# Attention by pairs of heads with keys on partitions, in a Flamingo-style block on Trainium2

## The chip, the cores and the metric

The program runs on the 8 cores of one Trainium2 chip. Each core handles one batch item; the cores exchange nothing. The time is device microseconds of the slowest core.

## What is computed

The block is a gated cross-attention with 16 heads, and then a gated mixture of experts (one shared and seven routed, two chosen per token). Only the attention is changed. Cut to it, for one batch item with 256 queries, 1601 context rows, model width 128 and head width 64:

```python
q = (layernorm(x) @ Wq + bq) / 8        # 256 x (16 heads x 64)
k = ctx @ Wk + bk                       # 1601 x (16 x 64)
v = ctx @ Wv + bv
probs = softmax(q_h @ k_h.T)            # per head: 256 x 1601
x = x + tanh(g_xattn) * (concat_h(probs @ v_h) @ Wo + bo)
x = x + tanh(g_ffn) * experts(layernorm(x))
```

All data are float32. A product that must keep float32 accuracy is made from operands split into a high and a low fp32r part, in three passes (high by high, and the two mixed products), by the helper `split3`.

## The kernel before

**Work and tiles.** Each core transposes its context once (`transpose_ctx`), splits it into `ctxT` (128 x 1602, high and low), and then runs head by head. Keys are never formed: for head n the query is multiplied by Wk (`queries_pair`, then `queries`, which contracts over 64 rows), so that `qT` has width 128, and `score_chunk` multiplies it with `ctxT`. The term that the key's bias adds is the same for all keys of a query; `q_dot_bk` and `exp_shift` put it in the exponent's shift.

**One head.** Queries stand on partitions. For each half of 128 queries (`qt`) there are four chunks of scores of 512, 290, 512 and 288 keys, in the four PSUM banks `S`, three passes each. VectorE takes the maximum of each chunk (`chunk_maximum`), then that of the row (`row_maximum`). ScalarE writes the exponentials to `probs` in two instructions per half and gets the row sums with them. TensorE transposes `probs` in 26 tiles of 128 x 128 (`transpose_probs`, two PSUM banks `T`), VectorE copies them to `probsT` (`copy_probs`), and `weighted_values` multiplies them with the values `vs`: 13 key tiles in plain float32, even key tiles into PSUM partitions 0 to 63 and odd ones into 64 to 127 of `PV`. A plain float32 matmul leaves two records in the trace. `project` multiplies with Wo, and `accumulate` adds the result, divided by the row sum, to `x1`.

**Order.** Each engine's program is written out by hand and waits on semaphores. The loop `for n in range(H)` puts the scores of head n between the transposes and products of head n-1. Values (`values`, from `v_tickets`) are formed two key tiles at a time for four heads ahead, in bank `QO`, which also serves queries and projections.

**Around it.** SyncE loads the experts' weights in the middle of the attention; GpSimd splits them. After the last `accumulate` come layernorm, routing and the eight experts, which the change leaves as they are but for the banks that they use.

## Time and profile before

| | |
|---|---|
| median of 3 runs | 277.38 us (277.07 to 278.21) |
| the profiled execution: own time | 278.07 us |
| its span on the slowest core, core 5 | 276.3 us |
| TensorE matmul busy | 265.1 us, 96% |
| VectorE busy | 204.4 us, 74% |
| ScalarE busy | 114.6 us, 41% |
| GpSimd busy | 60.7 us, 22% |

The span reaches from the core's first to its last instruction; the own time holds 1.77 us more. Matmuls are pipelined, so that a row of the timeline overlaps the next one; the pace of a group is the distance from its start to the start of the next group. A matmul's record in the trace goes on until its result has left the array.

### The profile page before, as it was taken

The page shows a single profiled execution, that of the slowest core. Times are in us where ns is not written, and L with a number is a line of the kernel's source. Part 1 is how long each engine was busy: PE and PEld are TensorE (multiplying, and loading weights), DVE is VectorE, ACT ScalarE, POOL GpSimd, SP SyncE. Part 2 cuts the span into 40 slices and gives each one's busy share as a digit, 9 for nine tenths or more (in the row PEclk, how much of TensorE's full clock was granted, in tenths as well). Part 3 has the DMA queues.
Part 4 walks back from the last instruction along what each step waited for, and adds up shares of the span by engine and source line. Part 5 has one row for each costly group of instructions (what it writes and reads, how often), then busy time and mean ns, then how long its engine had stood idle before and what let it go on. Part 6 is the DMA issues. An engine that isn't in the chain of part 4 may idle for free.

```text
span 276.3 us, 5056 instructions; the slowest of 8 cores (269.5 to 276.3 us)
## 1 busy us (share of the span) xinstructions
PE 265.1 (96%) x1835; PEld 214.1 (78%) x1835; DVE 204.4 (74%) x516; ACT 114.6 (41%) x252; POOL 60.7 (22%) x74
## 2 busy tenths in 40 slices
PE   6699999999999899999999999999999999989995
PEld 5498787878786678787878787878787777689994
DVE  2454996868796978686868786868687978539975
ACT  2316452444344334443443344434433443046762
POOL 4278800000099999700000000000000000010000
PEclk9858999999999999999999999999999999999998
DMA  4894000000334243000000000000000000000000
GB/s 103 203 214 80 1 1 2 0 4 0 84 92 139 82 137 98 2 0 2 0 0 4 0 2 0 1 2 0 2 0 1 2 0 2 0 2 0 4 0 19
DMA packets 11655, 8.89 MB, mean 32 GB/s; under 512 B 1566, under 2 KB 11120, under 8 KB 11632
## 3 DMA queue, kind: packets, MB, share of 16 engines
q1 hardware_dynamic: 11312, 8.44, 12.6%
q8 instruction: 15, 0.25, 0.4%
q10 hardware_dynamic: 320, 0.14, 0.3%
q14 instruction: 8, 0.07, 0.1%
HBM read 8.45 MB, written 0.13 MB: 31 GB/s over the span
## 4 chain that ended last, share of the span: by engine, by line
issue 47%; PE 29%; POOL 14%; DMA 4%; SPq 2%; ACT 2%; DVE 1%; POOLq 0%; DVEq 0%
PE S L940 7%; POOL w_spare L404 6%; POOL w_spare L401 4%; PE S L1220 4%; PE PV L1084 4%; DMA ctx_raw<-in_ctx 3%; PE T L1062 3%; PE QO L940 3%; PE T L1220 2%; PE PV L1252 2%; PE QO L1252 1%; POOL w_spare L402 1%; POOL w_spare L405 1%; POOL w_first L404 1%; DMA w_raw<-in_L_ffn_shared_down 1%
## 5 line engine op out<-in xcount | busy, mean ns | idle before, releaser
L940 PE MATMUL S<-ctxT,qT 128*128 128x512 f32 (+2 forms) x384 | 91.9, 369 | 0.1
L662 DVE TENSOR_REDUCE cmax<-S 128x1 f32<-128x512 f32 (+2 forms) x128 | 70.3, 569 | 26.5 <-PE S L940 24.7
L940 PEld LDWEIGHTS S<-ctxT,qT 128*128 128x128 f32 x384 | 62.8, 194 | 12.0 <-issue 5.0
L477 ACT ACTIVATE probs<-S,shift 128x802 f32<-128x802 f32 x64 | 58.9, 926 | 13.7 <-DVE shift L676 13.7
L1062 PE MATMUL T<-ident,probs 128*128 128x128 f32 (+1 forms) x406 | 63.1, 275 | 1.3 <-DVE probsT L657 1.2
L657 DVE COPY probsT<-T 128x512 f32<-128x512 f32 x94 | 62.3, 679 | 0.0
L1084 PE MATMUL PV<-probsT,vs 128*64 128x256 f32 (+1 forms) x416 | 56.9, 388 | 0.0
L1062 PEld LDWEIGHTS T<-ident,probs 128*128 128x128 f32 (+1 forms) x406 | 48.7, 140 | 8.9 <-DVE probsT L657 2.3
L1084 PEld LDWEIGHTS PV<-probsT,vs 128*64 128x64 f32 (+1 forms) x416 | 28.5, 136 | 16.5 <-issue 3.6
L463 ACT ACTIVATE vs<-QO 128x512 f32<-128x512 f32 (+1 forms) x25 | 14.1, 564 | 65.2 <-PE QO L940 65.2
L352 POOL TENSOR_TENSOR rstd<-var_eps,power 128x2 f32<-128x2 f32 x2 | 1.4, 706 | 129.7 <-DVE var_eps L584 129.7
L940 PE MATMUL QO<-wv_s,ctxT 128*128 128x256 f32 (+1 forms) x138 | 22.8, 299 | 0.0
L940 PEld LDWEIGHTS QO<-wv_s,ctxT 128*128 128x128 f32 (+1 forms) x138 | 18.2, 190 | 0.4 <-issue 0.4
L451 ACT ACTIVATE qT<-QO 128x256 fp32r<-128x256 f32 x15 | 5.8, 384 | 29.3 <-PE QO L940 29.3
L404 POOL TENSOR_TENSOR w_spare<-w_raw,w_spare 128x960 fp32r<-128x960 f32 x7 | 15.7, 2237 | 0.5
L697 DVE SCALAR_TENSOR_TENSOR x<-QO,rden,x 128x128 f32<-128x128 f32 x32 | 9.7, 345 | 8.0 <-PE QO L1094 8.0
L1094 PEld LDWEIGHTS QO<-wo,o_sb 128*128 128x128 f32 x64 | 8.3, 190 | 6.5 <-issue 6.5
L477 ACT ACTIVATION_READ_ACCUMULATOR probs<-S,shift 128x1 f32 x64 | 12.9, 201 | 0.0
L401 POOL TENSOR_TENSOR w_spare<-w_raw,ones 128x960 fp32r<-128x960 f32 x7 | 12.5, 1784 | 0.0
L1094 PE MATMUL QO<-wo,o_sb 128*128 128x128 f32 x64 | 11.3, 298 | 0.7 <-ACT o_sb L482 0.7
L401 POOL TENSOR_TENSOR w_first<-w_raw,ones 128x960 fp32r<-128x960 f32 x1 | 1.8, 1786 | 42.2 <-DMA w_raw<-in_L_ffn_shared_down 42.2
L610 DVE SCALAR_TENSOR_TENSOR qp<-QO,bcol,qp 128x256 fp32r<-128x256 f32 x8 | 3.9, 484 | 9.2 <-ACT qp L443 9.2
(159 smaller groups left out, 277.3 us busy)
## 6 DMA issues: line engine op xcount, KB each, us to landing
w_raw<-in_L_ffn_routed_gate SPq DMA_DIRECT2D x7, 176.0 KB, 2.3
w_raw<-in_L_ffn_routed_up SPq DMA_DIRECT2D x7, 176.0 KB, 2.4
wo<-in_L_xattn_Wo SPq DMA_DIRECT2D x2, 512.0 KB, 12.6
w_raw<-in_L_ffn_routed_down SPq DMA_DIRECT2D x14, 64.0 KB, 2.3
ctx_raw<-in_ctx SPq DMA_DIRECT2D x3, 256.0 KB, 8.4
wq_raw<-in_L_xattn_Wq SPq DMA_DIRECT2D x1, 448.0 KB, 9.1
probs<-in_L_xattn_bk SPq DMA_DIRECT2D x1, 448.0 KB, 10.6
wk_raw<-in_L_xattn_Wk SPq DMA_DIRECT2D x1, 448.0 KB, 10.0
```

Of the source, the lines that this page charges most:

```text
L401: pool.tensor_tensor(w[:, 0, full], w_raw[:, k, full], ones[:, 0:1].to_broadcast([P, 2 * HID + 2 * D]), ALU.mult)
L404: pool.tensor_tensor(w[:, 1, full], w_raw[:, k, full], w[:, 0, full].bitcast(F32), ALU.subtract)
L463: act.activation(vs[0:n, q % 2, t0:t0 + m, :, :].rearrange("p t a f -> p (t a f)"), bank[0:n, 0:m * QH * DH], ACT.Copy).then_inc(signal, 1)
L477: act.activation(probs[:, u % 3, at:at + w], S[:, 2 * part:2 * part + 2, :].rearrange("p c n -> p (c n)")[:, 0:w], ACT.Exp, bias=shift[:, ...
L657: dve.tensor_copy(probsT[:, n % 2, kt:kt + 4, qt * P:(qt + 1) * P], bank.rearrange("p (m q) -> p m q", m=4)).then_inc(signal, 1)
L662: dve.tensor_reduce(cmax[:, qt, c:c + 1], S[:, c, 0:CHUNKS[c][2]], AX.X, ALU.max).then_inc(chunk_max, 1)
L697: dve.scalar_tensor_tensor(x1[:, t, :], QO[:, t * D:(t + 1) * D], rden[:, n % 2, t:t + 1], x1[:, t, :], ALU.mult, ALU.add).then_inc(signal, 1)
L940: last = pe.matmul(o, stationary(s), moving(m), start=start and i == 0, stop=stop and i == 2)
L1062: last = pe.transpose(bank[0:w, i * P:(i + 1) * P], probs[:, (2 * n + qt) % 3, kt * P:kt * P + w], ident[:, :])
L1084: last = pe.matmul(PV[side * DH:(side + 1) * DH, 0:SQ], vs[0:w, q % 2, kt, a, :], probsT[0:w, n % 2, kt, :], start=(kt < 2), stop=(kt >= K ...
L1094: last = pe.matmul(QO[:, t * D:(t + 1) * D], o_sb[:, n % 2, t * P:(t + 1) * P], wo2[:, n, :], start=True, stop=True)
L1220: last = pe.matmul(o[0:n, :], expert(e)[:, s, part * HID + at:part * HID + at + n], xnT[:, m, :], start=(i == 0), stop=(i == 2))
```

## The change

Two heads (a pair j) are processed together; there are 8 pairs. Keys are now formed: `keys` makes the 128 rows of two heads' keys for a chunk of about 400 context rows in three passes, and ScalarE and VectorE split them into `kT`. Head 0 of a pair lies on partitions 0 to 63 and head 1 on 64 to 127, in `kT` and in `qT`. Every score matmul contracts over 64 rows; the two heads' matmuls stand next to each other in the program and use different halves of the array's rows and different PSUM banks.

The scores are computed twice. `maxima` computes them with queries on partitions, in one pass of the high parts, eight times two matmuls of about 400 keys per pair; VectorE reduces them. `transpose_maxima` turns the negated maxima into rows, and VectorE copies them to `mrow`. `scores` computes them with keys on partitions, in units of two key tiles (seven units per pair): first a matmul of ones with `mrow`, 512 wide, that puts the negated maximum of each query in the bank, and then three passes of 256 queries per key tile and head. So `probs` comes out of ScalarE as `weighted_values` needs it, and the transposes and copies of probabilities go. Since keys lie on partitions, the row sums can't come with the exponentials: GpSimd adds up the units (`add_probabilities`), and `sum_probabilities` contracts the sum with ones.

PSUM is now a ring of five banks `R` (scores, maxima), a ring of two banks `W` (queries, keys, values, sums, projections, transposed maxima) and `PV`. Maxima, queries, keys and values of the next pair or quad are put between the units. The experts' weights are split by ScalarE and VectorE in pairs 2 to 5.

```diff
+CHUNKS = [(0, 402, 402), (402, 402, 402), (804, 400, 400), (1204, SKE - 1204, SK - 1204)]
+UNITS = [(2 * u, 2) for u in range(6)] + [(KT - 1, 1)]
+RING = 4
+NR_BANKS, NW_BANKS = 5, 2
+MAX_IN = {1: (0,), 2: (1, 2), 3: (3, 4), 4: (5, 6), 5: (7,)}
+EXPERT_IN = {(j, u): 2 * (j - 2) + (u == 5) for j in range(2, 6) for u in (3, 5)}
...
+        def maxima(j, i):
+            c, qt = i // QT, i % QT
+            at, n, _ = CHUNKS[c]
+            banks = [r_for(("M", j, i, h)) for h in range(2)]
+            pe.wait_ge(q_hi, j + 1)
+            pe.wait_ge(k_hi, NC * j + c + 1)
+            for h in range(2):
+                rows = half_rows(h)
+                pe.matmul(banks[h][:, 0:n], qT[rows, j % 2, 0, qt * P:(qt + 1) * P], kT[rows, j % 2, 0, at:at + n],
+                          start=True, stop=True).then_inc(row_done[h], 1)
...
+            for h in range(2):
+                rows = half_rows(h)
+                pe.matmul(banks[h][0:w, 0:m * SQ], ones_r[rows, 0:w], mrow[rows, j % 2, 0:m * SQ], start=True, stop=False, skip_group_check=True)
+            for i in range(m):
+                at = (t0 + i) * P
+                for s, r in PASSES:
+                    for h in range(2):
+                        rows = half_rows(h)
+                        last = pe.matmul(banks[h][0:w, i * SQ:(i + 1) * SQ], kT[rows, j % 2, s, at:at + w], qT[rows, j % 2, r, :],
+                                         start=False, stop=(s, r) == PASSES[-1], skip_group_check=True)
...
+        def r_for(key):
+            i = R_AT[key]
+            if i >= NR_BANKS:
+                pe.wait_ge(*freed_by(R_ORDER[i - NR_BANKS]))
+            return r_bank(key)
...
+        for j in range(NP):
+            for u in range(NU):
+                scores(j, u)
+                if j + 1 < NP:
+                    for i in MAX_IN.get(u, ()):
+                        maxima(j + 1, i)
+                if u:
+                    weighted_values(j, u - 1)
+                elif j:
+                    weighted_values(j - 1, NU - 1)
+                if j + 1 < NP:
+                    if u == 0:
+                        queries(j + 1)
+                        keys(j + 1, 0)
+                        keys(j + 1, 1)
+                    if u in (1, 2):
+                        keys(j + 1, u + 1)
+                if u == 2 and j:
+                    sum_probabilities(j - 1)
+                    project(j - 1)
+                if value_group(j, u):
+                    values(*value_group(j, u))
+                if u == NU - 1 and j + 1 < NP:
+                    transpose_maxima(j + 1)
```

TensorE before, a stretch in the middle of one head: `S` are scores, `T` transposed probabilities, `QO` a group of values.

```order
L940 MATMUL S<-ctxT,qT 128x512 [waits exp_done]
L940 MATMUL S<-ctxT,qT 128x512 x2
L940 MATMUL S<-ctxT,qT 128x290 x3
L1062 MATMUL T<-ident,probs 65x128 [waits exp_done,t_free]
L1062 MATMUL T<-ident,probs 65x128
L940 MATMUL QO<-wv_s,ctxT 128x256 [waits wv_split,v_copied,qo_free]
L940 MATMUL QO<-wv_s,ctxT 128x256 x5
```

TensorE after, unit 4 of a middle pair: L967 is the row of maxima, L973 the twelve score matmuls, L945 the maxima of the next pair, L991 the products with the values, L880 a group of values.

```order
L967 MATMUL R<-mrow,ones_r 128x512 [waits max_done,exp_done]
L967 MATMUL R<-mrow,ones_r 128x512
L973 MATMUL R<-qT,kT 128x256 x12
L945 MATMUL R<-kT,qT 128x400 [waits q_hi,k_hi,max_done]
L945 MATMUL R<-kT,qT 128x400
L945 MATMUL R<-kT,qT 128x398 [waits q_hi,k_hi,exp_done,max_done]
L945 MATMUL R<-kT,qT 128x398
L991 MATMUL PV<-probs,vs 64x256 [waits v_copied,exp_done]
L991 MATMUL PV<-probs,vs 64x256 x3
L880 MATMUL W<-wv_s,ctxT 128x256 [waits wv_split,acc_done]
L880 MATMUL W<-wv_s,ctxT 128x256 x5
```

The second pair of maxima of a unit now waits for an exponential (`exp_done`): with five banks, the bank of its second head is the one that this unit's own first scores fill.

TensorE after, from the end of a pair to the second group of the next pair's keys:

```order
L952 MATMUL W<-ident,nmax 128x128 [waits neg_max,v_copied]
L952 MATMUL W<-ident,nmax 128x128
L967 MATMUL R<-mrow,ones_r 128x512 [waits k_lo,m_row,q_lo,zeros,max_done,exp_done]
L967 MATMUL R<-mrow,ones_r 128x512
L973 MATMUL R<-qT,kT 128x256 x12
L991 MATMUL PV<-probs,vs 64x256 [waits v_copied,exp_done]
L991 MATMUL PV<-probs,vs 64x256
L880 MATMUL W<-xnT,wq_s 128x256 [waits wq_split,v_copied]
L880 MATMUL W<-xnT,wq_s 128x256 x2
L880 MATMUL W<-ctxT,wk_s 128x402 [waits wk_split,m_row]
L880 MATMUL W<-ctxT,wk_s 128x402 x2
L880 MATMUL W<-ctxT,wk_s 128x402 [waits wk_split,q_lo]
```

The first scores now stand right behind the transposes of the maxima and wait for the copy of them (`m_row`); the second group of keys waits for the query's split (`q_lo`), since `W` has two banks.

ScalarE after, at the same place:

```order
L473 ACTIVATE probs<-R 128x512 [waits den_added,row_done0,pv_done1,pv_done0]
L473 ACTIVATE probs<-R 128x512 [waits row_done1]
L478 ACTIVATE o_sb<-PV 128x512 [waits pv_done1,pv_done0]
L448 ACTIVATE qT<-W,bcol 128x256 [waits q_ps]
L453 ACTIVATE kT<-W,bcol 128x402 [waits k_ps] x2
```

Two exponentials and the copy of the last pair's output stand ahead of the query's split there.

## Rows read from the trace of the kernel before

**Rows 1.** Span and granted clock of the slowest core.

```profile
core 5: 276.3 us, clock 0.979
```

**Rows 2.** Busy time by stage: length, engines (count), PEclk, DMA share, GB/s.

```profile
0.00:28.69 28.69, 23.26 (x118) 20.09 (x118) 13.29 (x38) 10.57 (x24) 16.47 (x34) 0.82 0.70 144
28.69:233.50 204.81, 203.52 (x1404) 158.52 (x1402) 161.77 (x388) 83.81 (x182) 43.49 (x40) 1.00 0.08 22
...
241.54:276.30 34.76, 30.92 (x259) 29.84 (x256) 25.05 (x80) 19.04 (x44) 0.70 (x1) 0.98 0.02 5
```

**Rows 3.** Timeline of TensorE over one head: start, us, engine, line, what.

```profile
155.43 0.98 PE L940 MATMUL S<-ctxT,qT 128*128 128x512 f32 x3
...
159.00 0.95 PE L940 MATMUL QO<-wv_s,ctxT 128*128 128x256 f32 x6
159.88 1.08 PE L1084 MATMUL PV<-probsT,vs 128*64 128x256 f32 x8
160.89 0.71 PE L1094 MATMUL QO<-wo,o_sb 128*128 128x128 f32 x4
161.44 0.60 PE L1062 MATMUL T<-ident,probs 128*128 128x128 f32 x4
...
165.56 0.62 PE L940 MATMUL QO<-qp,wkT 64*128 64x256 f32 x3
166.11 0.66 PE L1062 MATMUL T<-ident,probs 128*128 128x128 f32 x4
166.70 1.95 PE L1084 MATMUL PV<-probsT,vs 128*64 128x256 f32 x16
168.57 0.61 PE L940 MATMUL QO<-xnT,wq_s 128*128 128x256 f32 x3
169.12 0.65 PE L1084 MATMUL PV<-probsT,vs 65*64 65x256 f32 x2
169.69 0.98 PE L940 MATMUL S<-ctxT,qT 128*128 128x512 f32 x3
```

**Rows 4.** Pieces of the chain that ended last: start, us, what.

```profile
51.01 1.09 PE S L940 x6
...
264.60 2.06 PE S L1220 x18
```

**Rows 5.** Timeline: the transposes that keep TensorE warm after attention.

```profile
240.73 2.78 PE L1105 MATMUL S<-ident 128*128 128x128 f32 x24
```

**Rows 6.** Groups by shape: busy us, mean ns of one, idle before.

```profile
L657 DVE COPY probsT<-T 128x512 f32<-128x512 f32 x94 | 62.3, 679 | 0.0
...
L662 DVE TENSOR_REDUCE cmax<-S 128x1 f32<-128x512 f32 x64 | 44.0, 687 | 25.3 <-PE S L940 24.7
...
L940 PE MATMUL QO<-wv_s,ctxT 128*128 128x256 f32 x126 | 20.4, 298 | 0.0
...
L404 POOL TENSOR_TENSOR w_spare<-w_raw,w_spare 128x960 fp32r<-128x960 f32 x7 | 15.7, 2237 | 0.5
L662 DVE TENSOR_REDUCE cmax<-S 128x1 f32<-128x290 f32 x32 | 14.5, 453 | 1.0
...
L463 ACT ACTIVATE vs<-QO 128x512 f32<-128x512 f32 x21 | 12.6, 598 | 53.8 <-PE QO L940 53.8
...
L558 ACT ACTIVATE hs<-hid 128x512 fp32r<-128x512 f32 x8 | 5.0, 628 | 3.8 <-DVE hid L873 3.8
...
L610 DVE SCALAR_TENSOR_TENSOR qp<-QO,bcol,qp 128x256 fp32r<-128x256 f32 x8 | 3.9, 484 | 9.2 <-ACT qp L443 9.2
L443 ACT ACTIVATE qp<-QO,bcol 128x256 fp32r<-128x256 f32 x8 | 3.8, 474 | 10.9 <-PE QO L940 10.9
```

**Rows 7.** Timeline of ScalarE: two instructions back to back.

```profile
159.98 0.60 ACT L463 ACTIVATE vs<-QO 128x512 f32<-128x512 f32 x1 [4.06 <-PE QO L940]
160.48 0.92 ACT L477 ACTIVATE probs<-S,shift 128x802 f32<-128x802 f32 x1
```

**Rows 8.** Timeline at the start: transposes of the context's second group.

```profile
11.73 0.84 PE L971 MATMUL T<-ident,ctx_raw 128*128 128x128 f32 x4 [1.21 <-DMA ctx_raw<-in_ctx]
```

More of the change, by code:

```diff
@@ L1010, in value_products, with values @@
+        def values(q, g):
+            bank = w_for(("V", q, g))
+            pe.wait_ge(wv_split, 2 if q else 1)
             t0, m = V_GROUPS[g]
@@ new lines, in weighted_values @@
+        def weighted_values(j, u):
+            U, q = NU * j + u, j // 2
+            t0, m = UNITS[u]
+            w = KLAST if t0 == KT - 1 else P
+            pe.wait_ge(exp_done, 2 * U + 2)
+            pe.wait_ge(v_copied, V_AT[(q, u)] + 1)
+            if u == 0 and j:
+                pe.wait_ge(o_copied, j)
+            for h in range(2):
+                a = 2 * (j % 2) + h
+                for i in range(m):
+                    kt, side = t0 + i, (t0 + i + h) % 2
+                    last = pe.matmul(PV[side * DH:(side + 1) * DH, h * SQ:(h + 1) * SQ], vs[0:w, q % 2, kt, a, :],
+                                     probs[0:w, U % RING, h, i * SQ:(i + 1) * SQ], start=(u == 0 and h == 0), stop=(kt >= KT - 2),
+                                     skip_group_check=True)
+                    if h == 1 or m == 1:
+                        last.then_inc(pv_done[side], 1)
@@ L1092, in project, with sum_probabilities @@
+        def sum_probabilities(j):
+            bank = w_for(("den", j))
+            pe.wait_ge(den_ready, j + 1)
+            for i in range(2 * QT):
+                h, t = i // QT, i % QT
+                last = pe.matmul(bank[:, 2 * i:2 * i + 2], den[:, j % 2, h, t * P:(t + 1) * P], ones[:, 0:2], start=True, stop=True)
+            last.then_inc(den_ps, 1)
+        def project(j):
+            bank = w_for(("o", j))
+            pe.wait_ge(o_copied, j + 1)
             pe.wait_ge(wo_loaded, 32)
-            for t in range(QT):
-                last = pe.matmul(QO[:, t * D:(t + 1) * D], o_sb[:, n % 2, t * P:(t + 1) * P], wo2[:, n, :], start=True, stop=True)
@@ L1095, in project @@
[L1095 removed]
+            for i in range(2 * QT):
+                h = i // QT
+                last = pe.matmul(bank[:, i * D:(i + 1) * D], o_sb[:, j % 2, i * P:(i + 1) * P], wo2[:, 2 * j + h, :], start=True, stop=True)
+            last.then_inc(o_ps, 1)
         def sum_crow():
[L1098 removed]
+            bank = w_for("crow")
             pe.wait_ge(bvw_ready, 1)
[L1100 removed]
+            pe.matmul(bank[:, 0:D], ones[:, :], bvw[:, 0, :], start=True, stop=True).then_inc(crow_ps, 1)
@@ L1187, in _ @@
-        for g in (3, 4, *DRAIN):
-            transpose_probs(H - 1, g)
-        project(H - 2)
-        for g in range(4):
-            weighted_values(H - 1, g)
-        project(H - 1)
+        keys(0, 2)
+        maxima(0, 2)
+        maxima(0, 3)
+        transpose_ctx(3)
+        keys(0, 3)
+        maxima(0, 4)
+        values(0, 0)
+        maxima(0, 5)
+        values(0, 1)
+        maxima(0, 6)
+        values(0, 2)
+        maxima(0, 7)
+        values(0, 3)
+        values(0, 4)
+        values(0, 5)
```

1060 lines of the change are left out of this document (438 added, 622 removed).

## The prediction

> **What bounds the kernel now.** I read the spans first: core 5 is slowest with 276.3 us [rows 1]. Then the busy times by stage [rows 2]: in the 204.8 us from 28.69 to 233.50 TensorE is busy 203.5, VectorE 161.8, ScalarE 83.8, GpSimd 43.5, at a granted clock of 1.00. So the attention costs what TensorE's program costs, and the timeline of TensorE gives that: one head runs from 155.43 to 169.69, 14.26 us [rows 3], two heads 28.5. The start takes 28.7 us and everything after attention 34.8 [rows 2]. The question is what TensorE's program costs for a pair of heads after the change, waits included.
>
> **Prices from the rows.** A pass of 256 columns costs 0.115 us (18 in 2.06) [rows 4]. Six score matmuls with 3 x 512 + 3 x 290 = 2406 columns take 1.09 us [rows 4], 0.453 ns per column: 0.18 for 400, 0.23 for 512. A matmul of 128 columns that loads 128 columns of weights costs 0.109 (24 records in 2.78 less 0.28 for the last one's end) [rows 5]. The float32 products with the values go by column halves: 8 records from 159.88 to 160.89 are 1.01 us, 16 from 166.70 to 168.57 are 1.87 [rows 3]. So 8 more records cost 0.86, or 0.215 for two of 256 float32 columns that run side by side, and a group pays 0.15 on top. `project` is 4 records in 0.55 [rows 3]. Three passes of 256 should be 0.345, yet the group of 64-row matmuls (165.56 to 166.11) and the queries' group behind the values' products (168.57 to 169.12) take 0.55 each [rows 3]: changing the kind of matmul costs about 0.2. As a test, the list gives a head of before 4.36 (scores) + 2.83 (26 transposes) + 3.45 (products) + 1.67 (two groups of values) + 3 x 0.55 = 13.96, against 14.26 seen: 2% are missing, and I add them below.
>
> **What goes.** Per pair, 52 transposes (5.7 us) and the old scores (8.7 us), the two `queries` (1.1 us) and VectorE's copies of `probsT`, 0.68 each [rows 6].
>
> **What comes, if the two row halves run side by side.** No row of before has two row halves at once. The nearest are the column halves: 2 x 256 float32 columns in 0.215 us, where one 128-column record of `project` takes 0.14. Below, a pair of 256-column row-half matmuls could cost one pass (0.115), above, two (0.23). I take 0.115 for two, since the other axis of the array shows full overlap. Per full pair of heads:
> - scores: six units of 0.23 (maximum row) + 6 x 0.115 + 0.1 for the change of kind (half of 0.2, as the values ahead are fp32r too; bounds 0 and 0.2) = 1.02, and 0.56 for the last unit: 6.7
> - maxima: 8 x 0.18 = 1.4
> - products with the values: 6 x 1.01 + 0.58 = 6.6
> - values: 19.5 passes and 3.5 changes of kind: 2.9
> - query and keys: 0.55 + 0.54 + 0.54 + 0.74 + 0.74 = 3.1
> - row sums 8 x 0.109, plus 0.1; `project` 2 x 0.55; transposed maxima 0.22: 2.3
>
> That is 23.0, with the missing 2% 23.5 us of work, 5 us less than the 28.5 now.
>
> **What TensorE waits for.** A matmul's result is out 0.28 us after its start (the mean of its record is 298 ns, the first of a group being longer) [rows 6]. The values' group ends at 159.95 [rows 3] and ScalarE starts on it at 159.98 [rows 7]; I take 0.04 to 0.05 for a signal. A wait ahead of a load of weights exposes its 0.1 us. ScalarE needs 0.60 for 512 elements, 0.50 when the next follows at once (159.98 to 160.48) [rows 7].
> - The fifth bank. In units 2, 3 and 4 the second pair of maxima needs the bank of the same unit's first scores. From the last score matmul: 0.28 + 0.04 + 0.60 + 0.05 + 0.1 = 1.07, less its own 0.12 and the first pair of maxima (0.18): 0.75 us, three times: 2.3.
> - The maxima's row, the wait that takes the transposes' place: nothing is queued between `transpose_maxima` and the next pair's scores, and all of TensorE's program stands behind them. 0.28 + 0.04 + 0.68 (VectorE, 512 elements) [rows 6] + 0.05 = 1.05.
> - The second group of keys, with bank `W`: counted from the end of the first unit's scores, ScalarE starts at 0.2, does two exponentials and the output's copy (3 x 0.50), then the query at 1.7 (0.474), VectorE its low part (0.484) [rows 6], so TensorE goes on at 2.8. Till then it has 0.58 + 0.55 + 0.54 = 1.7 of work: 1.1.
> - `project` needs the bank of the fourth group of keys: 0.2 + 0.6 + 0.65 + 0.15 (400 elements lie between the rows of 256 and 512), less the row sums (1.0): 0.6.
>
> Together 5.0 us. Bounds: 0 if all are covered, 5.0 if none is; the order rows show nothing queued between producer and waiter in the first two, so I take 5.0. In pairs 2 to 5 the experts' high parts (two times 512 elements at 0.628, rows 6, some 1.1 us) stand ahead of unit 4's exponentials (0.6 late), and their low parts ahead of the maxima's copy (0.7 late): 1.3 more.
>
> A full pair is thus 23.5 + 5.0 = 28.5, in pairs 2 to 5 29.8: what the transposes cost comes back as waits. The other engines stay below that: VectorE 16 maxima of 400 (between 0.453 and 0.687) [rows 6] and some 6 us of rest, 15; ScalarE 14 exponentials, keys, values and copy, 13; GpSimd five sums of 1024 at 2.33 ns (2237 ns for 960) [rows 6] and two of 512, 14. They cost nothing while TensorE needs 28.5; without that cover GpSimd's 14.4 would be first.
>
> **The sum.** Start: `maxima` of pair 0 stand ahead of the first exponential, on VectorE in the order in which the context comes. From the second group's transposes at 11.73 [rows 8]: high and low parts, keys, their high and low parts, to 16.2; four maxima, 18.2; the same chain for group 3, 21.2, four maxima, 23.2; group 4, 25.6; eight maxima, 29.6; row maxima, transposes and copy, 31.3. Pair 0 has no row sums, projection and old products: 24.8. Pair 1 28.7, pairs 2 to 5 4 x 29.8 = 119.2, pair 6 without values 25.6, pair 7 with scores, products and projection alone 15.6: 213.9. Last sums, fold, row sums and `accumulate` 4.3, the rest 34.8. 31.3 + 213.9 + 4.3 + 34.8 = 284.3 against 276.3. The own time of the profiled execution lies 1.77 above its span, the median 0.69 below that own time: 285.4.
>
> The Trainium skill, TensorEngine Tiling (Array Packing), Key Properties, speaks against the change: changing the tiling mode drains TensorE. The program changes it three times per unit, 21 times per pair; before it was some 16 times (three groups of products and one of 64-row matmuls per head, in and out). The trace agrees as far as the 0.2 and 0.15 us above go; by the page alone, with each drain at the 0.2 of these rows, the sum would gain 0.1 us for each of 56 units, 5.6 us.
>
> **Rivals.**
> - *The waits are covered* (faster). The mechanism is the fifth-bank wait: 0.75 us in 21 places, 15.8 us. It would be gone if TensorE had 0.75 us of other work there or the exponential ended so much earlier; 269.6. It decides when the waits and work together fall by 8 us, 1.15 per pair. For it: ScalarE is 41% busy. Against: the order puts the wait before that work.
> - *The weights of the two halves load one after the other.* 0.109 for each load makes 0.218 for each pair of passes: 39 x 0.103 = 4.0 and 0.3 for the maxima per full pair, 34 in all: 319. Against: column halves show no such thing, but they load 64 columns each, and 2 x 0.055 hides under 0.215.
> - *The row halves don't overlap at all*: 39 x 0.115 + 1.5 + 1.4, less 0.5 of waits, 6.9 per pair, 6.0 in the last: 54; 340.
>
> On the second, the Trainium skill, TensorE: Matmul & The Clock Gate, LDWEIGHTS, says that a load takes its number of columns at 1.2 GHz and that fewer rows save nothing. The rows' 0.109 for 128 columns agrees. Its Part 3 says that matmuls of different row groups start some 4 ns apart; no run here shows that.
>
> **Chances.** The forecast 0.62, its own range 278 to 296 from 0.1 us per unit of unknown switching, half of the q and `project` waits, and 2% of work. Waits covered 0.22, loads in turn 0.07, no overlap 0.09. The range from 266 to 320 leaves out the last rival and a little below. A measurement tells a change of over 0.5% (1.4 us): faster 0.24, same 0.06, slower 0.70.
>
> **What the profile will show.** If I am right: score rows (L973) at a pace of 12 in 0.7 us, TensorE idle about 5 us per pair, before L945 until ScalarE's exponentials, before L967 until VectorE's copy, before L880 until `qT`'s low part; no L1062; GpSimd busy half of the attention and waited for by none; scores starting at 31. It is wrong if L973's pace is 12 in 1.3, if idle time before L945 is below 0.3 us a time, or if ScalarE's exponentials wait for GpSimd's sums.

## The result and the profile after

The changed kernel takes 316.28 us (314.54 to 316.59), the kernel before on the same chip 277.79 us (277.07 to 278.27): 1.1375 times as long [1.1324, 1.1426]. The forecast was 285.4 us. The direction was right; the rise is 38.5 us and not 8, and the time lies outside the forecast's own range of 278 to 296. In some executions of any kernel the cores of one die take longer at a lower clock: the ratios compare executions without that, and where a profiled one has it (those of e4 and e14 below), the rows are from another core.

The page's first lines after the change (span; busy time, share of the span, instructions) and its row of the clock, in tenths of full speed over 40 slices:

```profile
span 312.7 us, 5376 instructions; the slowest of 8 cores (309.1 to 312.7 us)
PE 258.1 (83%) x2003; PEld 190.3 (61%) x2003; DVE 171.0 (55%) x356; ACT 130.8 (42%) x258; POOL 126.9 (41%) x92
PEclk9956999999999999599968998799959999979999
```

TensorE is no longer busy throughout (83%), and its clock falls to about half again and again. The stages of core 0, cut where the first scores (L967) of each pair start: start, pairs 0 to 6, then pair 7 with what follows it, then from the second layer norm's transposes to the end. The columns are those of [rows 2], with the stretch's length behind its bounds:

```profile
0.00:34.99 34.99, 24.84 (x109) 18.62 (x110) 16.29 (x36) 10.59 (x20) 15.97 (x33) 0.80 0.44 103
34.99:61.82 26.83, 23.09 (x198) 15.94 (x198) 12.20 (x24) 12.65 (x25) 13.83 (x7) 1.00 0.00 1
61.82:90.83 29.01, 24.66 (x210) 17.13 (x211) 14.60 (x32) 11.86 (x23) 19.92 (x13) 1.00 0.14 35
90.83:123.78 32.95, 25.71 (x217) 18.22 (x218) 19.50 (x34) 14.62 (x28) 16.74 (x12) 1.00 0.08 21
123.78:158.40 34.62, 27.40 (x208) 18.86 (x209) 19.75 (x34) 14.13 (x27) 15.08 (x8) 0.90 0.12 32
158.40:193.40 35.00, 28.62 (x217) 20.17 (x218) 19.50 (x34) 14.94 (x28) 14.83 (x8) 0.90 0.12 32
193.40:227.93 34.53, 27.29 (x208) 18.82 (x209) 19.78 (x34) 14.13 (x27) 15.08 (x8) 0.90 0.06 16
227.93:256.26 28.33, 24.82 (x194) 16.87 (x194) 13.81 (x30) 10.61 (x20) 12.60 (x7) 0.89 0.00 1
256.26:280.17 23.91, 22.79 (x205) 17.61 (x205) 11.84 (x26) 8.25 (x16) 2.86 (x3) 0.93 0.01 2
280.17:312.70 32.53, 28.91 (x242) 28.03 (x240) 23.70 (x73) 19.05 (x44) 0.00 (x0) 1.00 0.02 5
```

Against the forecast's terms: start +3.7, pair 0 +2.0, pair 1 +0.3, pairs 2 to 5 137.1 against 119.2 (+17.9), pair 6 +2.7, all behind it 56.4 against 54.7 (+1.7). These are 28.3 us, and the span exceeds its forecast by 28.4; the other 2.5 of the 30.9 us lie between the span and the median. Nearly two thirds of the miss in the span are in the four pairs that split experts' weights.

**What the forecast named is there.** TensorE's timeline in pair 0 (start, us, engine, line, what, and in brackets the idle time ahead with its releaser):

```profile
38.33 0.81 PE L880 MATMUL W<-ctxT,wk_s 128*128 128x402 f32 x3 [1.03 <-DVE qT L593]
39.07 0.50 PE L967 MATMUL R<-mrow,ones_r 64*128 64x512 f32 x2
39.40 0.87 PE L973 MATMUL R<-qT,kT 64*128 64x256 f32 x12
40.11 0.34 PE L945 MATMUL R<-kT,qT 64*128 64x402 f32 x2
...
44.07 0.45 PE L945 MATMUL R<-kT,qT 64*128 64x402 f32 x2 [0.55 <-issue]
```

Twelve score matmuls on half the rows take 0.71 us from the first start to the next group's (39.40 to 40.11): two at once, 0.118 a pair; the forecast said 12 in 0.7. The second group of keys waits 1.03 (forecast 1.1), the second pair of maxima 0.55 (forecast 0.75). The table of waits adds them up (total us, times, longest):

```profile
PE R L967 <- DVE mrow L618: 13.7, 7, 3.1
PE R L945 <- DVE cmax L606: 9.5, 15, 0.6
...
PE R L945 <- issue: 5.1, 6, 1.0
PE R L967 <- DVE cmax L606: 5.0, 4, 1.2
```

The maxima's row was to cost 1.05 us a time; 13.7 us in seven waits is twice that, and the longest is 3.1. The wait of the second maxima is there 21 times (9.5 + 5.1 us, 0.7 a time, forecast 0.75), that of `project` (L1011) six times, 3.4 us in all, 0.6 a time as forecast. L967 waiting for the maxima (`cmax`) is a wait that the forecast did not have.

**What it did not name.** The timelines of pair 3, first VectorE, then GpSimd, then TensorE:

```profile
146.27 1.16 DVE L653 TENSOR_TENSOR w_spare<-w_raw,w_spare 128x960 fp32r<-128x960 f32 x1 [2.61 <-ACT w_spare L486]
147.35 2.46 DVE L654 TENSOR_TENSOR w_spare<-w_raw,w_spare 96x128 fp32r<-96x128 f32 x1
149.73 3.14 DVE L606 TENSOR_REDUCE cmax<-R 128x1 f32<-128x400 f32 x6
...
154.87 1.41 DVE L653 TENSOR_TENSOR w_spare<-w_raw,w_spare 128x960 fp32r<-128x960 f32 x1 [1.74 <-ACT w_spare L486]
156.20 1.34 DVE L654 TENSOR_TENSOR w_spare<-w_raw,w_spare 96x128 fp32r<-96x128 f32 x1
157.47 0.68 DVE L618 CAST mrow<-W 128x512 fp32r<-128x512 f32 x1
```

```profile
147.28 2.37 POOL L387 TENSOR_TENSOR den<-den,probs 128x1024 f32<-128x1024 f32 x1 [2.28 <-ACT probs L473]
...
155.46 1.94 POOL L390 TENSOR_TENSOR den<-den,probs 65x512 f32<-65x512 f32 x1 [0.19 <-ACT probs L473]
```

```profile
150.43 0.50 PE L967 MATMUL R<-mrow,ones_r 64*128 64x512 f32 x2 [1.24 <-DVE cmax L606]
...
154.88 0.44 PE L952 MATMUL W<-ident,nmax 128*128 128x128 f32 x2
158.40 0.50 PE L967 MATMUL R<-mrow,ones_r 64*128 64x512 f32 x2 [3.08 <-DVE mrow L618]
```

L654 subtracts 128 columns and takes 2.46 us, where L653 ahead of it does 960 columns in 1.16. It starts 0.07 us after GpSimd's sum and ends (149.81) when that ends (149.65). The maxima behind it run as a block of six, late, and TensorE waits 1.24 us for them. At the second split VectorE's queue stands 1.74 us until ScalarE's high part is there; then come 1.41 and 1.34 us of split, again beside a sum of GpSimd, and only then the copy of the maxima's row, whose transposes had begun at 154.88. The forecast put that copy at 0.7 us late; the wait is 3.08 us instead of 1.05, so 2.0 late.

A row of the trace of before already looks like this: a sum of two columns (L680) that took 0.97 us while GpSimd ran three sums between 30.18 and 32.82. The same line takes 0.15 us at 157.06, the first row here (VectorE twice, then GpSimd):

```profile
157.06 0.15 DVE L680 TENSOR_TENSOR dsum<-den 128x2 f32<-128x2 f32 x1
30.52 0.97 DVE L680 TENSOR_TENSOR dsum<-den 128x2 f32<-128x2 f32 x1
```

```profile
30.18 2.64 POOL L390 TENSOR_TENSOR wv_raw<-wv_raw 128x512 f32<-128x512 f32 x3
```

Behind the long waits the clock falls. On core 0 the wait of 2.26 us ahead of pair 3 ends at 123.78, and 1.2 us later this stretch begins:

```profile
124.94:131.76 6.82, 6.74 (x33) 4.53 (x32) 1.75 (x3) 3.56 (x7) 0.00 (x0) 0.50 0.16 45
```

Its granted clock is 0.50, 1.2 GHz. On every core TensorE waits 2.3 us ahead of pairs 3 and 5 and 3.1 us ahead of pairs 4 and 6. Taken over the eight cores, each of the 16 waits of 3.1 us comes with such a stretch, but only 11 of the 16 waits of 2.3 us do. Core 5 keeps its clock at 1.00 in pair 3 and takes 32.57 us for it (123.74 to 156.31), where core 0 takes 34.62 for the same program: the half clock costs 2.05 us.

### The profile page after: what moved, and what is told of

Same layout as the page of the kernel before. It is cut to its first block, busy times and chain, and to the rows that moved or that the text cites. A ratio compares the mean times of both kernels' runs of the same rounds, so it can differ in the third digit from the quotient of the medians.

```text
span 312.7 us, 5376 instructions; the slowest of 8 cores (309.1 to 312.7 us)
## 1 busy us (share of the span) xinstructions
PE 258.1 (83%) x2003; PEld 190.3 (61%) x2003; DVE 171.0 (55%) x356; ACT 130.8 (42%) x258; POOL 126.9 (41%) x92
## 4 chain that ended last, share of the span: by engine, by line
PE 64%; DVE 18%; ACT 8%; issue 4%; POOL 3%; DMA 1%; ACTq 0%; DVEq 0%
PE W L880 14%; PE PV L991 13%; PE R L973 11%; PE R L967 7%; PE R L1119 5%; PE R L945 4%; DVE cmax L606 4%; DVE w_spare L654 4%; PE W L1011 3%; POOL den L387 3%; DVE w_spare L653 3%; ACT probs L473 2%; PE PV L1022 2%; DVE kT L599 2%; ACT kT L453 2%
## 5 line engine op out<-in xcount | busy, mean ns | idle before, releaser
L387 POOL TENSOR_TENSOR den<-den,probs 128x1024 f32<-128x1024 f32 x28 | 66.4, 2370 | 64.2 <-ACT probs L473 64.0
L473 ACT ACTIVATE probs<-R 128x512 f32<-128x512 f32 (+1 forms) x112 | 57.2, 562 | 77.9 <-PE R L973 77.8
L606 DVE TENSOR_REDUCE cmax<-R 128x1 f32<-128x402 f32 (+2 forms) x128 | 66.7, 568 | 15.5 <-PE R L945 14.4
L991 PE MATMUL PV<-probs,vs 128*64 128x256 f32 (+1 forms) x416 | 58.9, 402 | 0.1
L973 PE MATMUL R<-qT,kT 64*128 64x256 f32 (+1 forms) x624 | 48.7, 288 | 0.0
L973 PEld LDWEIGHTS R<-qT,kT 64*128 64x128 f32 (+1 forms) x624 | 47.2, 193 | 2.0
L967 PE MATMUL R<-mrow,ones_r 64*128 64x512 f32 (+1 forms) x112 | 27.9, 492 | 18.6 <-DVE mrow L618 13.7
L599 DVE SCALAR_TENSOR_TENSOR kT<-W,bcol,kT 128x402 fp32r<-128x402 f32 (+2 forms) x32 | 20.3, 634 | 34.7 <-ACT kT L453 34.6
L880 PE MATMUL W<-ctxT,wk_s 128*128 128x402 f32 (+2 forms) x96 | 31.0, 441 | 9.7 <-DVE ctxT L588 6.5
L945 PE MATMUL R<-kT,qT 64*128 64x402 f32 (+2 forms) x128 | 25.7, 397 | 14.5 <-DVE cmax L606 9.5
L991 PEld LDWEIGHTS PV<-probs,vs 128*64 128x64 f32 (+1 forms) x416 | 25.3, 138 | 17.6 <-issue 6.5
L880 PEld LDWEIGHTS W<-ctxT,wk_s 128*128 128x128 f32 x96 | 19.4, 234 | 19.1 <-issue 12.6
L967 PEld LDWEIGHTS R<-mrow,ones_r 64*128 64x128 f32 (+1 forms) x112 | 10.8, 184 | 31.6 <-issue 27.3
L880 PE MATMUL W<-wv_s,ctxT 128*128 128x256 f32 (+1 forms) x156 | 26.8, 309 | 0.5 <-ACT vs L459 0.5
L880 PEld LDWEIGHTS W<-wv_s,ctxT 128*128 128x128 f32 (+1 forms) x156 | 21.0, 195 | 10.0 <-issue 9.2
L945 PEld LDWEIGHTS R<-kT,qT 64*128 64x128 f32 x128 | 13.1, 193 | 21.3 <-issue 13.3
L593 DVE SCALAR_TENSOR_TENSOR qT<-W,bcol,qT 128x256 fp32r<-128x256 f32 x8 | 3.9, 484 | 28.4 <-ACT qT L448 28.4
L653 DVE TENSOR_TENSOR w_spare<-w_raw,w_spare 128x960 fp32r<-128x960 f32 x7 | 8.6, 1233 | 16.0 <-ACT w_spare L486 16.0
```

Of the source, the lines that this page charges most:

```text
L387: pool.tensor_tensor(den[:, j % 2], den[:, j % 2], probs[:, U % RING], ALU.add).then_inc(den_added, 1)
L473: act.activation(probs[0:n, U % RING, h, 0:m * SQ], r_bank(("S", j, u, h))[0:n, 0:m * SQ], ACT.Exp).then_inc(exp_done, 1)
L599: dve.scalar_tensor_tensor(kT[:, j % 2, 1, at:at + n], w_bank(("K", j, c))[:, 0:n], bcol[:, BK + j:BK + j + 1], kT[:, j % 2, 0, at:at + n] ...
L606: dve.tensor_reduce(cmax[:, j % 2, qt, h, c:c + 1], r_bank(("M", j, i, h))[:, 0:CHUNKS[c][2]], AX.X, ALU.max).then_inc(max_done, 1)
L653: dve.tensor_tensor(w[:, 1, full], w_raw[:, k, full], w[:, 0, full].bitcast(F32), ALU.subtract)
L880: last = pe.matmul(o, stationary(s), moving(m), start=start and i == 0, stop=stop and i == 2)
```

## The experiments

The theory: the forecast's model of TensorE holds, and what it missed is the experts' split. There VectorE loses time in two ways: it stands still beside GpSimd's sums, and its queue is held until ScalarE's part is done; the clock then falls behind the waits. Rival 1: ScalarE's time for the split, ahead of the exponentials, is the cost. Rival 2: VectorE is behind as a whole, and any wait removed comes back. Rival 3: the row halves overlap less than they seem to.

Medians in us, and ratios to the kernel before in the runs of the same chip (its median there lies between 277.70 and 278.94, so that differences between rows of different chips are good to about 1 us):

| kernel | time | ratio, 95% interval |
|---|---|---|
| changed | 316.28 | 1.1375 [1.1324, 1.1426] |
| e1_no_sums | 304.42 | 1.0901 [1.0841, 1.0961] |
| e2_pool_split | 297.45 | 1.0665 [1.0627, 1.0703] |
| e3_maxima_later | 311.34 | 1.1153 [1.1107, 1.1198] |
| e4_heads_in_turn | 342.05 | 1.2199 [1.2105, 1.2293] |
| e5_rows_early | 313.96 | 1.126 [1.1195, 1.1324] |
| e6_keys_spread | 312.58 | 1.1188 [1.1122, 1.1253] |
| e7_four | 266.09 | 0.9532 [0.9494, 0.957] |
| e8_six | 254.38 | 0.9118 [0.9082, 0.9153] |
| e9_start | 310.20 | 1.1172 [1.1115, 1.123] |
| e10_hold_clock | 311.33 | 1.1201 [1.1161, 1.1242] |
| e11_low_parts | 298.13 | 1.0735 [1.0695, 1.0775] |
| e12_split_back | 291.76 | 1.0506 [1.0419, 1.0592] |
| e13_copy_first | 270.36 | 0.971 [0.9662, 0.9759] |
| e14_tight_no_sums | 263.60 | 0.9449 [0.9416, 0.9483] |

**Without GpSimd's long sums** (e1). The row sums are left out: the sums run over 2 columns instead of 1024 or 512.

```diff
-pool.tensor_tensor(den[:, j % 2], den[:, j % 2], probs[:, U % RING], ALU.add)
+pool.tensor_tensor(den[:, j % 2, :, 0:2], den[:, j % 2, :, 0:2], probs[:, U % RING, :, 0:2], ALU.add)
```

> GpSimd's sums of probabilities are cut to two columns per head (the row sums are left out; every signal stays). Theory A, contention: in pairs 2 to 5 VectorE's second split instruction (two inputs from SBUF) stands still while GpSimd's sum runs (2.46 us instead of 0.3), the maxima's row comes late, TensorE idles over 2 us and its clock then halves for 6.8 us. Then without the sums that instruction is back at 0.3 us, the granted clock stays at 1.0 after the start, pairs 2 to 5 fall from 33 to 35 us to about 30.5, and the time falls by about 15 us to 301. Theory B, queueing: the splits cost only by standing ahead of others in ScalarE's and VectorE's programs; then pairs 2 to 5 stay at 33 or more and the time changes by under 3 us.

304.42 us, 11.9 less (expected 15). Pairs 2 to 5 take 123.0 us instead of 137.1 (core 4), as expected; the clock, though, does not stay up: two stretches at half clock remain, behind waits of 1.75 us ahead of pairs 4 and 6. L654's group in the changed kernel, and in e1, where it is L655 (busy us, mean ns | idle ahead):

```profile
L654 DVE TENSOR_TENSOR w_spare<-w_raw,w_spare 96x128 fp32r<-96x128 f32 x7 | 12.7, 1821 | 0.0
```

```profile
L655 DVE TENSOR_TENSOR w_spare<-w_raw,w_spare 96x128 fp32r<-96x128 f32 x7 | 2.0, 281 | 0.0
```

The same instruction takes 281 ns without GpSimd's long sums and 1821 ns with them. The Trainium skill, SBUF — State Buffer, Who interferes with whom, states it: a VectorE instruction with two inputs in SBUF contends with a GpSimd instruction that reads SBUF, the one that gets the shared port pair holds it for its whole length, and the order of issue decides. The two groups agree, and so does the end of L654 together with the sum above. VectorE's maxima have one input, in PSUM, and those of 402 columns take 571 ns on average in both kernels.

**The split on GpSimd** (e2), between its sums, as GpSimd alone did it before the change [rows 6, L404]; and **only the low part there** (e11), the high part staying with ScalarE.

```diff
-                if (j, u) in EXPERT_IN:
-                    expert_hi(EXPERT_IN[(j, u)])
...
-                if (j, u) in EXPERT_IN:
-                    expert_lo(EXPERT_IN[(j, u)])
...
                 add_probabilities(j, u)
+                if (j, u) in EXPERT_IN:
+                    split_expert(EXPERT_IN[(j, u)])
```

> Undoes one part: the experts' weights are split by GpSimd again, between its sums (after units 2 and 4 of pairs 2 to 5). Theories A and B both expect pairs 2 to 5 at the 29 us of pair 1, no half clock in the attention, and some 23 us less: 293. Theory C, that TensorE's own work in the later pairs costs more than I priced: no more than 5 us less. If the sums become late for ScalarE's ring of four units, pairs 2 to 5 stay above 31.

> Only the low part of the experts' split moves from VectorE to GpSimd, behind its sums of units 3 and 5; the high part stays with ScalarE. Theory (what costs is VectorE's instruction on 96x128 that stands still for 2.4 us beside GpSimd's sum, and the maxima behind it): most of what e2_pool_split gained comes with this edit alone, 300 us (296 to 304). Rival (ScalarE's 1.2 us, ahead of the exponentials of the next unit, is as much of it): 308 us (305 to 312).

297.45 us, 18.8 less (expected 23); with the low part alone 298.13, 18.2 less. So VectorE's part is nearly all of it, and rival 1 falls. No clock drop is left in pairs 2 to 5, in either: the granted clock is 1.00 over them. The four pairs one below the other (core 4 of e1, core 1 of e11, core 6 of e2; 137.10 in the changed kernel):

```profile
93.58:216.61 123.03, 103.11 (x850) 72.14 (x851) 65.04 (x136) 57.06 (x110) 7.39 (x28) 0.97 0.10 28
91.56:210.56 119.00, 100.17 (x852) 70.11 (x852) 55.29 (x120) 56.91 (x110) 76.64 (x46) 1.00 0.12 30
93.70:211.28 117.58, 100.14 (x850) 70.09 (x851) 58.23 (x120) 49.12 (x94) 93.54 (x63) 1.00 0.11 29
```

Of the 19.5 us that the split costs there, 14.1 go with GpSimd's sums (with the half clock that follows from the standstill), 4.0 more with the low part's move off VectorE, and 1.4 are left for ScalarE. The total of e2 falls short of its expectation because its start takes 37.8 us on the profiled core and its last stretch has a lower clock (see e10).

**Each of the named waits by itself.** e3 puts a unit's second pair of maxima behind the weighted values, e5 the transposes of the maxima right behind the last unit's scores, e6 the second group of keys into unit 1.

```diff
+                rest = MAX_IN.get(u, ()) if j + 1 < NP else ()
+                for i in rest[:1]:
+                    maxima(j + 1, i)
...
                     weighted_values(j - 1, NU - 1)
+                for i in rest[1:]:
+                    maxima(j + 1, i)
```

```diff
                 scores(j, u)
+                if u == NU - 1 and j + 1 < NP:
+                    transpose_maxima(j + 1)
```

```diff
                         keys(j + 1, 0)
+                    if u == 1:
                         keys(j + 1, 1)
+                        keys(j + 1, 2)
```

> One part alone: the second pair of maxima in units 2, 3 and 4 is put behind the products with the values, so that the wait for the fifth bank has 1 us of other work in front of it. If the wait is real, 21 waits of 0.55 to 1.0 us go: 12 to 14 us less, 303. If it only moves (the next unit's scores or VectorE's maxima are then late), under 4 us less.

> The transposes of the next pair's maxima are issued right behind the last unit's scores, ahead of the weighted values of unit 5 and of the values, so that VectorE's copy of the row (L618 in the trace of after) can run beside some 1.9 us of TensorE's work. Theory (the wait ahead of L967 is a copy that starts too late): the idle time of 0.98 us in the pairs without a split goes, 7 times about 1.0 us, so 309 us (305 to 313). In pairs 2 to 5 VectorE is late for another reason, the wait there shrinks by no more than 1 us. Rival (the transposes wait as long for the last maximum instead): the idle time moves from L967 to L952 and the time stays at 316 (314 to 318).

> The second key group of the next pair is moved from unit 0 to unit 1, ahead of the third. Theory (L880 of the second group waits because two banks are shared by query and keys and VectorE still reads the query's): the idle of 1.03 us ahead of it goes, 7 times, so 309 us (306 to 313); the L880 groups of unit 1 may then wait for each other for up to 0.5 us, which would leave 312. Rival (VectorE as a whole is behind at this place, so that whatever comes next waits): 316 (314 to 318).

In pairs 0 and 1 each gives what its wait was: e3 24.9 and 26.9 us against 26.8 and 29.0 (1.9 and 2.1, forecast 2.3), e6 25.8 and 27.9 (1.1, forecast 1.1), e5 25.9 and 28.0 (0.9 and 1.0, forecast 1.05). In pairs 2 to 5 little of it is left: 137.07 us in e5, 136.68 in e3 and 135.22 in e6, against 137.10. In e5 TensorE's idle time stays as it was (27.8 against 28.1 us), since the row waits for the split; there rival 2 holds. In e3 the twelve waits ahead of L945 go (9.0 us), but 4.0 us come back ahead of L967, whose four waits for the maxima grow from 5.0 to 9.0 us, and the clock takes the rest (e3, core 7):

```profile
86.86:223.54 136.68, 113.89 (x851) 79.22 (x851) 78.06 (x136) 57.63 (x110) 61.12 (x33) 0.87 0.09 25
```

Idle time falls by 5.3 us (28.1 to 22.8), and busy time grows by 4.9 (109.0 to 113.9) for the same matmuls, at a clock of 0.87 instead of 0.92. So the totals came out at 311.3 for e3 (expected 303), 314.0 for e5 (expected 309) and 312.6 for e6 (expected 309).

**Heads in turn** (e4): all matmuls of head 0 of a unit, then all of head 1.

```diff
-            for i in range(m):
-                at = (t0 + i) * P
-                for s, r in PASSES:
-                    for h in range(2):
+            for h in range(2):
...
+                for i in range(m):
+                    at = (t0 + i) * P
+                    for s, r in PASSES:
```

> The same score matmuls, but all of head 0's of a unit before all of head 1's, so that neighbours in the program use the same half of the rows. If the halves run side by side only when they alternate, a unit's scores go from 1.05 us to about 1.9, 6 us per pair, less 0.3 us per wait for the exponentials: 355 to 362. If the order is indifferent, because the two halves queue apart, no change.

```profile
39.82 0.49 PE L967 MATMUL R<-mrow,ones_r 64*128 64x512 f32 x1
40.15 0.51 PE L971 MATMUL R<-qT,kT 64*128 64x256 f32 x3
40.39 0.50 PE L967 MATMUL R<-mrow,ones_r 64*128 64x512 f32 x1
40.50 0.74 PE L971 MATMUL R<-qT,kT 64*128 64x256 f32 x6
```

Head 1's first matmul starts at 40.39, 0.24 us after the first three of head 0 and amid them: the two halves run side by side even when the program names them one after the other, only not over the whole length. A unit's scores, of which this is the first half, take 1.15 us until head 0's and 1.6 us until head 1's maxima start, instead of 1.04 for both, and pair 0 takes 28.1 us against 26.8. At 342.05 us neither of the two expected outcomes came, as the halves overlap in part. That they overlap, rival 3's question, is settled by the pace of 12 in 0.71; e4 shows that the interleaving of heads is worth 1.3 us in a pair with slack, and more where clock and waits join in (pairs 2 to 5 take 149.1 us at a clock of 0.89 against 137.1 at 0.92).

**The clock by itself** (e10). Idle transposes of the unit matrix ahead of the first scores of a pair, where TensorE waits anyway.

```diff
+HOLD = (0, 7, 7, 18, 24, 24, 24, 7)
...
+                if j:
+                    for _ in range(HOLD[j]):
+                        pe.transpose(banks[0][:, 0:P], ident[:, :], ident[:, :])
                 pe.wait_ge(q_lo, j + 1)
```

> The changed kernel with idle transposes of the unit matrix ahead of the first scores of pairs 1 to 7 (7, 7, 18, 24, 24, 24, 7 of them, 0.116 us each, into a bank that the scores then overwrite), where TensorE otherwise waits for the maxima's row; nothing else is changed. Theory (the stretches of 6.8 us at half clock in pairs 2 to 5 are started by the idle of 2.3 to 3.1 us ahead of the first scores, and each costs 2 us): the four stretches go, the waits stay, so 308 us (304 to 312). Rival (the clock falls for another reason, or the half clock only uses up time that TensorE would wait anyway): 316 (315 to 318).

Pair 3 in e10 (core 1), then the end of it:

```profile
125.42:158.03 32.61, 27.12 (x233) 19.57 (x234) 19.79 (x34) 13.82 (x27) 15.13 (x8) 1.00 0.13 34
274.30:309.40 35.10, 31.48 (x242) 30.70 (x240) 23.85 (x72) 19.35 (x44) 0.00 (x0) 0.85 0.02 5
```

Pairs 3 to 6 take 32.6, 33.2, 32.6 and 26.5 us at full clock against 34.6, 35.0, 34.5 and 28.3: 1.8 to 2.0 us for each stretch of 6.8 us at the lower level, 7.5 together. The time falls by 5.0 only (expected 8): after attention this run has a clock of 0.85 and needs 35.1 us where the changed kernel had 32.5 at 1.00. The same stands in the profiles of e2 and e3 on all cores and of e1, e9, e11 and e12 on some, so that differences of totals between these and the other kernels hold up to 2.6 us that the edit did not make in the attention.

**The start by itself** (e9): all transposes of the context and VectorE's part of them ahead of the first maxima, the values between the maxima.

```diff
         keys(0, 0)
         transpose_ctx(1)
+        transpose_ctx(2)
         keys(0, 1)
-        maxima(0, 0)
-        maxima(0, 1)
-        transpose_ctx(2)
+        transpose_ctx(3)
         keys(0, 2)
```

> The changed kernel with the new start alone (all of the context transposed ahead of the first maxima, the values between them). Theory (the start of 35.0 us is a chain in which each group of keys waits for VectorE to finish the maxima before it, 1.50, 2.65 and 2.35 us of idle, and the clock at half from 15.7 to 29.4 follows from that): scores begin at 28 as in e8_six (27.9), 7 us earlier, so 309 us (306 to 311). Rival (the gain of the start is lost again in the stalls of pairs 2 to 5, or needs the other edits): 313 to 316.

The first scores begin at 27.0 instead of 35.0 us, and the time is 310.20. So the chain that the theory names made the late start. Of the 8 us, 2.2 go again in pair 0 (29.0 us at a clock of 0.88) and 2.6 behind attention, where the clock is 0.85 on this core and the stretch takes 35.1 us.

**All together** (e7: e2, e3, e5, e6; e8: also e9's start, and `project` one unit later).

```diff
-        jobs += [("den", j - 1), ("o", j - 1)]
+        jobs.append(("den", j - 1))
+    if u == 3 and j:
+        jobs.append(("o", j - 1))
```

> Four edits together: both parts of an expert's weights are split by GpSimd between its sums (as in e2_pool_split), the second maximum of a unit behind the weighted values (as in e3_maxima_later), the maxima's transposes early, the second key group in unit 1. Theory (each wait is separate, and VectorE's standstill beside GpSimd is what kept e3_maxima_later from gaining in pairs 2 to 5): 297.5 less 2.1 x 7 for the maxima, 1.0 x 7 for the row, 1.0 x 7 for the keys, so 269 us (265 to 277); pairs 2 to 5 take 25 to 26 us each, as pair 0 does. Rival (VectorE is behind as a whole, so a wait removed comes back at the next one): the gains of e2 and e3 alone, 283 us (279 to 290).

> e7_four and two edits more: in the start all transposes of the context and VectorE's part of them come ahead of the first maxima, with the values' products between the maxima; and a pair's output product moves from unit 2 to unit 3, behind one more group of scores. Theory: the start of 37.8 us in e2_pool_split has 10 us of idle time and of half clock; with the context first the scores begin at 29 to 31, so 7 us less, and 0.56 us less in each of seven pairs, from e7_four's 269: 258 us (253 to 268), which is below the kernel before by 4 to 9%. Rival (the start is bound by the loads of the context and by GpSimd's split of the weights, with the clock low for want of work): start at 36 or later, 265 us (261 to 272).

266.09 and 254.38 us, both inside the expected ranges: 4.7% and 8.8% below the kernel before. With the split gone from VectorE the waits don't come back, and rival 2 falls outside the split. Stretches of e8 (core 3), pair 3 and pair 4:

```profile
101.12:124.91 23.79, 23.79 (x209) 16.86 (x209) 14.85 (x30) 12.43 (x24) 22.65 (x16) 1.00 0.17 47
124.91:149.94 25.03, 25.03 (x220) 18.11 (x218) 14.17 (x30) 12.04 (x23) 24.37 (x16) 1.00 0.16 45
```

TensorE has no idle time in a pair and needs 23.8 and 25.0 us, which is the work that the forecast put at 23.5 on average. GpSimd is busy 22.7 and 24.4 of it, so it is close to binding; no run tried that.

**The split given back** (e12: e8 with ScalarE and VectorE splitting as in the changed kernel), and two kernels that take its parts away: e13 with VectorE's second split behind the copy of the maxima's row, e14 with GpSimd's sums cut to two columns (row sums left out). The edit of e13 against e12:

```diff
-                if (j, u) in EXPERT_IN:
+                if (j, u) in EXPERT_IN and u == 3:
                     expert_lo(EXPERT_IN[(j, u)])
                 if u == NU - 1 and j + 1 < NP:
                     maximum_rows(j + 1)
+                    if (j, 5) in EXPERT_IN:
+                        expert_lo(EXPERT_IN[(j, 5)])
```

> e8_six with the split of the experts' weights given back to ScalarE and VectorE, as the changed kernel has it. Theory (the standstill delays the maxima by about 4 us in each of pairs 2 to 5, and no other wait of those pairs is longer): 254.4 plus 16 to 19, so 271 us (267 to 276), with the 96x128 instruction at about 1.8 us again. Rival (the other edits gave VectorE room, which takes the standstill up): 258 us (256 to 262).

> e12_split_back (291.8 us) with one move on VectorE: the low part of the second expert of a pair is taken behind the copy of the next pair's maxima's row instead of ahead of it. Theory (in VectorE's order the split waits for ScalarE's high part, 3.3 us at one place of e12_split_back, and the row's copy is held up behind both that wait and the standstill): the idle of up to 2.8 us ahead of the first scores and the half clock after it go, so pairs 2 to 5 take 27 to 29 us each instead of 31.8 to 34.1, and the time is 276 us (270 to 281). Rival (what costs is the standstill, wherever the instruction stands): 290 us (286 to 294).

> e12_split_back with GpSimd's sums of the probabilities cut to two columns (the row sums are left out, as in e1_no_sums). Theory of two parts (standstill beside GpSimd's sums, and VectorE's queue held up until ScalarE's high part is there): the 96x128 instruction takes 0.28 us instead of 1.82, which is 1.5 us off each of two maxima's waits per pair and with it most of the half clock, so 276 us (270 to 282), and what is left above e8_six's 254.4 is the wait for ScalarE. If the standstill is all of it: 258 us (255 to 262). If it is nothing of it: 290 us (287 to 294).

291.76, 270.36 and 263.60 us. Giving it back costs 37 us, not the 16 to 19 expected; e13 lies at the lower end of its range, and e14 far below the 276 expected. Pairs 2 to 5 in e8, e12, e13 and e14 (core 4 of e12, core 3 of the others):

```profile
76.09:173.73 97.64, 97.64 (x852) 69.90 (x851) 57.66 (x120) 48.92 (x94) 91.44 (x60) 1.00 0.14 39
76.99:205.34 128.35, 109.93 (x853) 77.51 (x851) 77.56 (x136) 57.16 (x110) 62.05 (x33) 0.89 0.10 28
75.56:188.55 112.99, 103.97 (x852) 73.51 (x851) 75.58 (x135) 56.71 (x110) 60.46 (x32) 0.94 0.12 34
76.55:183.75 107.20, 101.20 (x850) 72.45 (x851) 64.54 (x136) 57.05 (x110) 7.88 (x31) 0.97 0.13 36
```

With the split back (e12) the four pairs are 30.7 us longer: 18.4 idle, and 12.3 more of TensorE's busy time for the same matmuls, which is the clock at 0.89. The rest of the 37 us lies in pairs 0 and 6 (1.3 and 2.6) and behind them, at the lower clock of that stretch (2.0). e12's waits are of two kinds (core 6; the first row holds one of 1.0 of the start):

```profile
PE R L978 <- DVE mrow L628: 10.7, 5, 2.8
PE R L978 <- DVE cmax L616: 9.0, 4, 2.3
```

The copy first (e13) removes the first kind and leaves the second as it is; the time falls by 21.4 us, 15.4 of them in the four pairs. It takes two things out of the copy's way at once: the queue held for ScalarE and the standstill of the second split. VectorE's idle ahead of the split falls from 16.2 to 4.0 us, while the 96x128 instruction still takes 1.8 us, now behind the copy, where nobody waits for it:

```profile
L663 DVE TENSOR_TENSOR w_spare<-w_raw,w_spare 128x960 fp32r<-128x960 f32 x7 | 9.2, 1311 | 4.0 <-ACT w_spare L490 3.9
```

No standstill (e14) removes the second kind and shortens the first to 1.8 us at most; the time falls by 28.2 us, 21.2 of them in the four pairs. So the standstill is the larger part, and what e14 leaves above e8, 9.6 us in the four pairs, is what the split costs without it. The two edits overlap (21.4 + 28.2 is more than the 37.4), since both shorten the same wait for the row. That the same split costs 30.7 us in the four pairs here and 19.5 in the changed kernel is presumably because the other waits of its pairs cover some of the lateness; no run takes that apart.

## Why the prediction missed

**The steps that held.** The row halves run two at once (12 in 0.71). The waits: maxima 2.3 (1.9 and 2.1 by e3), row 1.05 (0.9 and 1.0 by e5), keys 1.1 (1.1 by e6), `project` 0.6 (0.6). The work of a full pair was put at 23.5 us; e8 shows 23.8 for an odd pair and 25.0 for an even one, without idle, 24.4 on average: 0.9 short, and no run shows which of its terms is. Pair 1 came out at 29.0 against 28.7, with 24.7 of busy time and 4.35 of idle time against 5.0: work too low and waits too high cancel, so the close total is partly luck. The two rivals of missing overlap did not occur; that the measured 316.3 us lies next to the 319 of the weights loaded in turn is chance, as the pace of 12 in 0.71 rules that out. On one of them the Trainium skill, TensorE: Matmul & The Clock Gate, Part 3, says that matmuls of different row groups start almost together; the pace of 12 in 0.71 agrees.

**The step that failed** is the price of the experts' split in pairs 2 to 5: high parts "0.6 late", low parts "0.7 late", together "1.3 more", 5.2 us for the four. It measured 19.5 us (137.1 against 117.6 in e2), 4.9 a pair. The main term was put at nothing: the forecast took VectorE's time from instructions without company and said of the other engines, GpSimd's sums among them, that they "cost nothing while TensorE needs 28.5". The sums hold VectorE up though nobody waits for them by a semaphore (281 ns become 1821), and the trace of before had such a row (0.97 us for two columns). Without them the split costs 5.4 us (123.0 in e1 against 117.6), close to the 5.2; with them 14.1 more. It also priced no clock: half the clock follows most of the waits of 2.3 us and all of 3.1, 2 us each time, and keeping the clock up gives 5.7 us in these pairs (e10), part of the same 19.5. And it did not see that VectorE's queue, with the copy of the maxima's row in it, stands until ScalarE's part is done; e13 shows how much moving that copy is worth, though together with the second standstill. The remaining 3.6 us of these pairs' miss are the 0.9 of each pair without the split (29.4 in e2 against 28.5).

**The start** was off by 3.7: TensorE runs at a clock of 0.80 there, while the forecast's chain was at the durations of before. e9 shows that the order made it: each group of the context stood in VectorE's queue behind maxima.

**Pair 0** was off by 2.0. It is busy for 23.1 us and idle for 3.7. The forecast gives no working for its 24.8; less the waits of 4.4 that it leaves there (5.0 without `project`) that is 20.4 of work, so the work is 2.7 too low. Part of it is that the forecast took all pairs at the average, and an even pair makes four groups of values (24 matmuls) where an odd one makes three (15). **Pair 6** (+2.7) has a stretch at half clock, and e10 takes 1.8 us of it away. Behind it, +1.7 stays unexplained but for a clock of 0.93 in pair 7.

**The rival "waits covered"**, 269.6 us, did not happen by itself, since the order put each wait where nothing covered it. By order alone, with each job on its engine of the changed kernel, e13 reaches 270.4 us, the earlier start included; e7, which also gives the split to GpSimd, 266.1.

## What to carry to other kernels

When work is moved between VectorE and GpSimd, look at who runs beside whom: here an instruction of VectorE with two operands in SBUF, ahead of something that TensorE waits for, took six times as long beside GpSimd's long sums. In an engine's queue, put the short copy that another engine waits for ahead of long work that itself waits for a third. And price a long wait of TensorE with the clock behind it: here most waits of 2.3 us, and all of 3.1, cost 2 us more.
